# Eight-core transformer kernel: third attention's softmax, output and last norm ordered tile by tile, with 13 zero products taken out and 6 set elsewhere

**Trace summary.** One profiled execution on the slowest core, in us unless ns is written; L12 is line 12 of the kernel. 1 busy time (PEld: TensorE's weight loads), 2 busy tenths in 40 slices (PEclk: granted clock), 3 DMA queues, 4 the chain that ended last, 5 costly groups with the idle time before them and its releaser, 6 DMA issues.

```text
span 127.1 us, 2776 instructions; the slowest of 8 cores (125.5 to 127.1 us)
## 1 busy us (share of the span) xinstructions
PE 98.8 (78%) x985; PEld 75.8 (60%) x985; DVE 102.9 (81%) x330; ACT 79.5 (63%) x178; POOL 16.5 (13%) x42
## 2 busy tenths in 40 slices
PE   0062880559699999999997977979888978788992
PEld 0041540427399999999765867969764436354481
DVE  3476779988799999996677889999888995767871
ACT  4238849176579866492389799998373571373550
POOL 6242001102210000000300000000012002204900
PEclk9999999999999999999999999999999999999999
DMA  6799999999300000000000000000000000000001
GB/s 94 142 265 284 307 317 343 332 300 345 156 0 0 0 5 0 0 0 8 0 0 0 5 0 5 0 5 0 0 5 3 0 0 0 3 0 0 5 0 41
DMA packets 3281, 9.44 MB, mean 74 GB/s; under 512 B 500, under 2 KB 1268, under 8 KB 3268
## 3 DMA queue, kind: packets, MB, share of 16 engines
q1 hardware_dynamic: 3268, 9.26, 24.7%
HBM read 9.13 MB, written 0.13 MB: 73 GB/s over the span
## 4 chain that ended last, share of the span: by engine, by line
PE 49%; DVE 30%; issue 7%; ACT 7%; DMA 3%; POOL 1%; SPq 0%; DVEq 0%; ACTq 0%
PE bank L1325 9%; PE bank L1182 6%; PE bank L1196 5%; PE bank L1184 5%; PE bank L1183 5%; DVE experts L1083 3%; DMA ctx_turned<-ctx_turned_dram 3%; DVE experts L1087 3%; PE bank L1335 3%; PE bank L1362 2%; PE bank L1206 2%; PE bank L1475 2%; PE bank L1390 2%; DVE weights_lo L912 2%; PE bank L1346 2%
## 5 line engine op out<-in xcount | busy, mean ns | idle before, releaser
L657 ACT ACTIVATE hidden<-bank,vectors 128x256 f32<-128x256 f32 x32 | 12.3, 483 | 5.9 <-PE bank L1184 5.9
L1196 PE MATMUL bank<-identity,normed 128*128 128x128 f32 x14 | 4.2, 344 | 11.4 <-DVE normed L902 11.0
L1325 PE MATMUL bank<-experts,hidden 128*128 128x128 f32 x96 | 12.4, 279 | 0.0
L1325 PEld LDWEIGHTS bank<-experts,hidden 128*128 128x128 f32 x96 | 11.7, 192 | 0.1
L550 POOL TENSOR_TENSOR tail_rstd<-tail_var_eps,minus_half 128x2 f32<-128x2 f32 x6 | 4.1, 697 | 49.7 <-DVE tail_var_eps L873 49.7
L1196 PEld LDWEIGHTS bank<-identity,normed 128*128 128x128 f32 x14 | 2.1, 152 | 13.7 <-issue 6.8
L1087 DVE TENSOR_TENSOR experts<-experts 128x1024 f16<-128x1024 f32 (+1 forms) x9 | 9.7, 1099 | 0.6 <-ACT experts L688 0.6
L1206 PE MATMUL bank<-zeros 128*128 128x512 f16 x37 | 9.5, 379 | 0.2 <-DVE fp_hidden L804 0.2
L1182 PE MATMUL bank<-qT_hi,experts_in_hi 128*128 128x256 f16 x32 | 8.7, 273 | 0.7 <-DVE qT_lo L761 0.7
L681 ACT ACTIVATE experts<-bank 128x512 f32<-128x512 f32 x16 | 8.7, 601 | 0.3 <-PE bank L1362 0.2
L1183 PE MATMUL bank<-qT_hi,experts_in_lo 128*128 128x256 f16 x32 | 8.7, 273 | 0.0
(11 more groups left out here) (275 smaller groups left out, 315.4 us busy)
## 6 DMA issues: line engine op xcount, KB each, us to landing
experts<-experts_dram SPq DMA_DIRECT2D x8, 512.0 KB, 13.3
weights_stage<-weights_dram SPq DMA_DIRECT2D x3, 512.0 KB, 8.3
weights_stage<-weights_dram SPq DMA_DIRECT2D x1, 832.0 KB, 19.2
weights_stage<-weights_dram SPq DMA_DIRECT2D x1, 640.0 KB, 19.0
fp_weight_rows<-fp_rows_dram SPq DMA_DIRECT2D x1, 576.0 KB, 17.5
weights_stage<-weights_dram SPq DMA_DIRECT2D x1, 424.0 KB, 5.7
weights_stage<-weights_dram SPq DMA_DIRECT2D x1, 196.0 KB, 18.4
bias_rows<-bias_rows_dram SPq DMA_DIRECT2D x1, 131.2 KB
```

Of the source, the lines that this page charges most:

```text
L657: z = a.activation(HF[:, k % NH, i * T:(i + 1) * T], b[:, i * T:(i + 1) * T], ACT.Gelu, bias=VEC[:, m:m + 1], scale=1.0)
L1196: i = nc.tensor.transpose(b[0:rows, n * P:(n + 1) * P], src, IDENT[:, :])
L1325: mm(col(b, j), HF[:, u, h:h + P], w2(k, m), start=m == 0, stop=False)
```

**Old kernel.**

| | before |
|---|---|
| time, median of 3 runs | 128.81 us (128.35 to 129.13) |
| profiled execution, its own time | 128.84 us |
| span of its slowest core (6) | 127.1 us |
| spans of the 8 cores | 125.5 to 127.1 us |
| TensorE matmul busy | 98.8 us, 78% |
| VectorE busy | 102.9 us, 81% |
| ScalarE busy | 79.5 us, 63% |
| GpSimd busy | 16.5 us, 13% |
| zero products (line 1206) | 37, busy 9.5 us |

**Computes.**

```python
def _L3_xattn_ref(texto, imagen, Wq, bq, Wk, bk, Wv, bv):
    q = texto @ Wq + bq
    k = imagen @ Wk + bk
    v = imagen @ Wv + bv
    scores = jnp.einsum('bqd,bkd->bqk', q, k) / jnp.sqrt(128)
    attn = jax.nn.softmax(scores, axis=-1)
    return jnp.einsum('bqk,bkd->bqd', attn, v)

# x: (8, 256, 128); the part of the model around the change
x = x + jnp.tanh(g_xattn[3]) * _L3_xattn_ref(_layernorm(x), ctx_1024, Wq, bq, Wk, bk, Wv, bv)
x = x + jnp.tanh(g_ffn[3]) * _L3_ffn_ref(_layernorm(x), router, experts_gate, ...)
```

**Modification.** The order of the steps from the softmax of the last attention to its last norm is changed, and with it three entries of `FILLERS`. Tile 0's transposition and eviction now stand ahead of tile 1's softmax, and tile 0's output product ahead of tile 1's transposition. The addition, statistics, subtraction and norm of tile 0 now stand together ahead of those of tile 1. The transposition of tile 1 still stands behind tile 0's in the last norm. Thirteen zero products (4 ahead of the transposition of `a3` tile 0, 4 ahead of `turn_p3` tile 0, 5 ahead of that of `f3` tile 0) go, and six (2 ahead of `turn_p3` tile 1, 4 ahead of the transposition of `f3` tile 1) are put in. Nothing that is computed changes.

```diff
@@ def order_of_steps():
-    def added(name, norm):
-
-        return [s for j in range(TT) for s in ((name, j), ("stats", (norm, j)))]
-
-    def normed(name):
-        return [("center", (name, j)) for j in range(TT)] + [("norm", (name, j)) for j in range(TT)] + turn(name)
...
-    o += [s for j in range(TT) for s in (("turn", ("a3", j)), ("s3", j))] + both("p3") + both("turn_p3") + [("silu_table", 1)] + both("weight3") + both("out3") + added("add_out3", "f3")
-    o += normed("f3") + [("logits3", 0), ("gate_up3", 0), ("route", "3"), ("shared3", 0), ("ff3", 0), ("gate_up3", 1), ("shared3", 1)]
+    o += [s for j in range(TT) for s in (("turn", ("a3", j)), ("s3", j))] + [("p3", 0), ("turn_p3", 0), ("p3", 1), ("out3", 0), ("turn_p3", 1), ("silu_table", 1)]
+    o += both("weight3") + [("out3", 1)] + [s for j in range(TT) for s in (("add_out3", j), ("stats", ("f3", j)), ("center", ("f3", j)), ("norm", ("f3", j)))]
+    o += turn("f3") + [("logits3", 0), ("gate_up3", 0), ("route", "3"), ("shared3", 0), ("ff3", 0), ("gate_up3", 1), ("shared3", 1)]
...
-FILLERS = {("turn", ("f2", 0)): [(3, None, 0)], ("turn", ("f2", 1)): [(3, None, 0)], ("turn_h", 0): [(7, "u2_used", TT), (7, "fp4_scaled", 2 * TT)], ("turn", ("a3", 0)): [(4, None, 0)],
-            ("turn_p3", 0): [(4, None, 0)], ("turn", ("f3", 0)): [(5, None, 0)], ("logits3", 0): [(2, None, 0)], ("turn_f3", (0, 0)): [(2, None, 0)]}
+FILLERS = {("turn", ("f2", 0)): [(3, None, 0)], ("turn", ("f2", 1)): [(3, None, 0)], ("turn_h", 0): [(7, "u2_used", TT), (7, "fp4_scaled", 2 * TT)],
+            ("turn_p3", 1): [(2, None, 0)], ("turn", ("f3", 1)): [(4, None, 0)], ("logits3", 0): [(2, None, 0)], ("turn_f3", (0, 0)): [(2, None, 0)]}
```

**Estimate beforehand.** No engine is full: a relay of short TensorE, ScalarE and VectorE steps bounds the time. Net about zero at the addition, 0.1 to 0.2 us behind it, up to 0.4 more: likeliest 0.35 less, 128.45 us, range 127.6 to 129.1.

**Outcome.** The kernel now needs 1.5% more time.

| | before | changed kernel |
|---|---|---|
| time, median | 128.71 us (128.35 to 129.13, 4 runs) | 130.43 us (130.03 to 130.88, 4 runs) |
| ratio to before | 1 | 1.0149, 95% interval 1.0105 to 1.0192 |
| profiled execution, its own time | 128.84 us | 130.28 us |
| span of its slowest core | 127.1 us (core 6) | 128.5 us (core 2) |
| spans of the 8 cores | 125.5 to 127.1 us | 125.7 to 128.5 us |

The change makes the kernel slower by 1.5%. The forecast was 128.45 us, with 127.6 to 129.1 as the range.

What follows compares the result with a forecast made beforehand.

Steps and rivals of the forecast that it cites:

- That TensorE's zero products cost what they take, and do nothing else: Ahead of tile 0's transposition: four zero products stand on the chain for 0.86 us, 0.215 each; not all returns.
- That all cores would do the same: Not stated in the forecast, which follows one relay of tile 0 and tile 1 and separates no cores.
- That tile 0's scores start earlier on VectorE, by up to 0.35 us: VectorE, busy with tile 1's statistics until 109.17, began tile 0's scores at 109.52, so tile 0 gains at most 0.35 us.
- the best case: Tile 1's addition in the stage before also comes sooner without the four products: up to 0.4 us more gained.
- That the eviction of tile 0 ahead of tile 1's exponential neither helps nor hurts, and that the addition of tile 1 comes out even: Softmax to addition: eviction ends near 111.65, exponential began at 111.66; 0.4 us lost against 0.33 slack, net about zero.
- That 0.1 to 0.2 us come back behind the addition, as VectorE then has one subtraction to do and not two,: Behind tile 1's addition only its own subtraction remains, where both stood until 115.48: 0.1 to 0.2 us gained.
- The way to the other side: Tile 0's late eviction holds up tile 1's exponential, two zero products add 0.43: about 129.3 us; slower by over 0.5%: 0.12.

**Why the prediction was wrong.**

**The main cause of the measured outcome is TensorE's clock.** The change takes out eight zero products between about 107 and 111 us and puts two in behind them. Without the eight, three of the eight cores in the profiled execution were granted half the clock from about 110 us on, for over six microseconds; in the three other executions three to six cores, not the same ones, have low means (0.918 to 0.987) and long spans. To compare cores, the times below are counted on each core from its addition of tile 0 to `X` in the feed-forward part before the change. The last addition of all came 19.01 to 19.02 us behind this mark in the kernel before, 19.04 to 19.06 on the five cores of the changed kernel that kept their clock, and 21.08 to 21.13 on the three that fell: a fall costs a core 2.04 to 2.09 us. As the time is that of the slowest core, the kernel pays for it each time: 1.0149. With the new order and the old table of zero products the kernel took 1.0014 of the time before, and the changed kernel with six zero products more in other gaps of the same stretch 1.0013, both with the full clock there on all cores of the profiled execution. With the old order and the new table cores fell too, and it took 1.0161; there 0.67 us of a core's way is not the clock's, but four zero products that in the old order stand between the two transpositions of the last norm.

**That TensorE's zero products cost what they take, and do nothing else: this is the step that failed.** The forecast counted them as 0.86 us on the chain of waits ahead of a transposition, of which up to 0.35 would come back, and held all else at full clock. The clock had no part in its sum and none in its story of a slower outcome. The profile before had the full granted clock (a 9 in each of the 40 slices of its slowest core), and that was read as a given, where it was what the products bought. In the stretch from 106.5 to 110 us TensorE was busy for 2.72 us before and for 2.01 to 2.14 after, with short products and waits between them. The Trainium skill ("TensorE: Matmul & The Clock Gate", Part 1, "What's actually happening") puts it as "the default state is throttled, and activity releases the throttle"; the traces agree, in that cores granted 1.00 up to about 110 us were granted 0.50 to 0.52 behind the stretch with less work, and all kept 1.00 with six products put into it.

**That all cores would do the same** was taken for granted too. Cores 2 and 3 did the same work up to 110 us (2.29 and 2.11 us busy on the one, 2.28 and 2.13 on the other), and one fell and the other did not. The same section of that page says that the monitor's window is free-running and doesn't restart with the kernel. That would explain it, and the traces fit, in that the cores that fall change from execution to execution; no run here moved a core's phase against it, so it is not shown.

**That tile 0's scores start earlier on VectorE, by up to 0.35 us** was right in kind, and 0.08 us more than its bound. Counted from the same mark, they began after 3.82 us on core 6 of the kernel before, and after 3.39 on core 3 of the changed kernel, which kept its clock: 0.43 gained. There it ends, as foreseen: tile 1's exponential came after 5.96 and 5.87 us, 0.09 earlier. VectorE's addition of tile 1 in the stage before, which was to come sooner in the best case, did not: it waits 0.91 us before and after.

**That the eviction of tile 0 ahead of tile 1's exponential neither helps nor hurts, and that the addition of tile 1 comes out even** was right. On the core that kept its clock the addition began after 8.59 us, and after 8.53 before the change. The two zero products ahead of tile 1's transposition moved its eviction from 7.09 to 7.34 us, and the slack ahead of the addition took that up.

**That 0.1 to 0.2 us come back behind the addition, as VectorE then has one subtraction to do and not two,** was wrong. Before, the subtraction of tile 0 took next to nothing on the way: VectorE's last operation of tile 1's statistics (L772 before, L766 after) takes 0.18 us, and both subtractions ran in a row of 0.45 that began 0.10 behind its start, so that tile 1's, of 0.29, began about 0.26 behind it. With tile 0's gone, tile 1's begins 0.22 behind it. That this time passes until the statistics are written is how the rows read; no run here tested it. The first two rows are of core 6 before, the last two of core 3 of the changed kernel:

```profile
114.93 0.18 DVE L772 BATCH_NORM_AGGREGATE mean_var<-stats 128x2 f32<-128x6 f32 x1
115.03 0.45 DVE L892 TENSOR_SCALAR normed<-x,mean_var 128x128 f32<-128x128 f32 x2
...
113.66 0.18 DVE L766 BATCH_NORM_AGGREGATE mean_var<-stats 128x2 f32<-128x6 f32 x1
113.88 0.29 DVE L886 TENSOR_SCALAR normed<-x,mean_var 128x128 f32<-128x128 f32 x1
```

Tile 1's subtraction began after 9.53 us, and after 9.49 or so before the change, where both tiles' stood in one row that ended at 115.48. So even without the clock's fall nothing would have come back: 19.04 us to the last addition against 19.02, and 19.20 with the old zero products put back into the new order. The change had no gain to give, and at full clock too the forecast would have been about 0.35 us too low.

**The way to the other side,** a late eviction and 0.43 us of zero products in full, with 129.3 us, is not what happened. A piece of it exists. With the four products ahead of tile 0's softmax transposition put back into the new order, the clock holds on all cores of the profiled execution and the kernel takes 128.79 us, 1.0043 of before, with 1.89 us from one exponential to the next where the changed kernel has 1.51, and 19.54 us from the mark to the last addition where it has 19.04.

**What to carry to other kernels.**

In a relay of short steps, products whose results nobody reads may be what holds TensorE at full clock, so before any are taken out, compare TensorE's busy time of that stretch with and without them, and price the half clock, which here was 2.04 to 2.09 us per core against at most 0.86 of products. If they are in the way, move them into gaps that TensorE has anyway (six of them in four gaps held the clock at 1.0013 of the time before), rather than drop them. Read from the trace whether a gap is still one in the order at hand: the same four products cost nothing in the new order, and in the old one the way of a core at full clock became 0.67 us longer. On eight cores, read span and clock of each core before any chain of waits: a fall that strikes only some cores in an execution still sets the time of the whole.

**What the runs showed of the hardware.**

No gap of TensorE was long when the clock fell: between 106 and 110 us, ahead of the fall, the longest idle time in front of a matmul was 0.55 us on core 2 of the changed kernel, by the modelled ends. What had changed was how much work lay between the gaps. The Trainium skill ("TensorE: Matmul & The Clock Gate", "A second HAM failure mode: psum-queue depth-cycling") tells of a kernel that cycles through PSUM banks and whose clock swings, as TensorE pauses briefly and often between groups of matmuls. These traces show the brief pauses too, at most 0.55 us each, though the waits are for steps of other engines and the clock falls once and does not swing.

Once low, the clock of core 2 stayed low for over six microseconds although TensorE was busy for 2.88 and 3.03 us of the two 3.5 us stretches behind the fall. The length of a fall was not always that: core 7 of the kernel with four products back ahead of the transposition of `a3` was low from about 111 to 114 us and lost 1.35 us by it, and core 1 of the one with the old order and the new table from about 108 to 118. At half clock a product takes longer (the four of tile 0's output 1.19 us on core 2, 0.68 on core 3), so the busy share rises, from 2.71 to 2.88 us of the stretch from 110 to 113.5 for 10 products in place of 17, and a high busy share by itself is no sign of a full clock.

Where the fall strikes decides what it costs. At 110 us it took 2.04 to 2.09 us of the relay. In the first 40 us a mean of 0.83 on core 0 of the kernel with six products in the gaps left that core with the shortest span of its execution, 125.8 us.

Which amount of work would be just enough wasn't measured. Four products ahead of the transposition of `a3` held the clock in some executions only (128.54 to 130.89 us). Four ahead of the softmax transposition of tile 0 held it on all cores of the profiled execution, but in one of 129.99 us a core has a mean of 0.987 and a span of 128.2 us. Six in the gaps held it in nine of ten executions, as far as the means show. That the second four did better because they lie in the thinner stretch is only argued.
